# Linear attention in a four-layer kernel: where the state updates stand in TensorE's queue, and how the gate logits are laid out

## The chip, the core and the metric

One Trainium2 chip, one of its cores. The time is that of the device for one launch, in microseconds; a kernel's time is the median of several runs. The kernel is one program of four layers: softmax attention, a feed-forward layer, linear attention with its own feed-forward part, and a mixture of eight experts.

## The reference

The change lies in the linear layer (the third) and in the gate logits of the fourth. x has 8192 rows of 256 features.

```python
# linear attention: 8 sequences of 1024, H=16 heads of 64
Q = phi(h @ Wq); K = phi(h @ Wk); V = h @ Wv            # phi = elu + 1, per head
S = cumsum(K^T V over time);  z = cumsum(K over time)
out = (Q S) / max(Q z, 1e-6);  x = x + out @ Wo
x = x + gelu(layernorm(x) @ Wf1) @ Wf2
# then the experts' gate, on the layer's normed result x3
probs = softmax(x3 @ Wg)        # Wg is 256 x 8; top 2 of 8 experts per row, each expert with a capacity
```

## The kernel before, in words

The linear layer works through the rows in 16 groups of 512 (two groups to a sequence are named b, s; B = 8), each as four tiles j of 128 rows. In a group, in TensorE's order (function `group` in its block):

- q and k for all 16 heads, feature-major (`QK`, 16 units), products split in high and low parts.
- `score(g, 0)`, then the turn of the last group's result (`turn_last`, unit `T3`).
- eight units `KT` (L1611): k is transposed back to rows; ScalarE copies each to `kt` (L1764). Then `last_logits` (L1585), two units `L`: for each tile, x3^T as the weights (128 columns) and Wg as 8 moving columns. VectorE copies them to `lg` (L1957).
- 16 positions n, with j = n // 4 and g4 = n % 4, four heads each; two positions are a pair d = n // 2 (eight heads). At the head of an even n, `score(g, d + 1)` makes the scores of the next pair (L1511), which VectorE masks (L2055). Then the numerators of position n (L1635 with the state, L1640 with the masked scores) go to `psum_n`, VectorE makes the denominators (L2121, L2126), ScalarE divides (L1734). Behind an odd n stands the update of the pair, k^T v of eight heads, in `psum_u` (L1652); VectorE adds it to `state` (L2146). In position 7 (COUNT_AT) the counts of the routing (`counts`) go into the same bank, ahead of the update.
- `turn_o` (L1527) behind the odd position g4 = 1 of tiles 1, 2 and 3, and once at the end: the outputs are transposed, ScalarE and VectorE (`low_outputs`, L2078) keep the high and the low part.
- the output product, v of the next group, the second norm's turn, the feed-forward part.

A `Ring` is a set of PSUM banks: `wait_free` waits until a unit's slot was emptied, `wait_full` until it was filled, and each waits in order on its engine. `UP` is the ring of `psum_u` with a single slot; `NUM` and `A` have two, `G` (`psum_g`) three. On VectorE, position n runs: a piece of the next group's first norm (n in FIRST_NORMS = 2, 3, 4, 7, 8, 9), the mask of the next scores (even n), wait for numerators n, denominators with three pieces of routing of the group before between them, for an odd n the addition of the update, and for g4 = 2 of tiles 1 to 3 the low parts of two turned outputs. VectorE adds update d only after it has waited for the numerators of 2d + 1, which read the old state.

Between an odd position's numerators and the next pair the queue of TensorE reads today:

```python
if n % 2 == 1:
    UP.wait_free(pe, g, d)
    if n == COUNT_AT and not first:
        counts(g - 1)
    ... 8 matmuls into psum_u, kt[:, j, head] as weights, v_aug as moving ...
    last.then_inc(UP.full[0], 1)
```

Of the kernel before, what the change touches and what calls it, by code (L numbers as in the profile page):

```python
# [14 lines left out]
P = 128  # L15
# [24 lines left out]
G4 = 4  # L40
# [1117 lines left out]
def linear_layer(nc, ident, minus_half, spot, x2_dram, g1, be1, Wq, Wk, Wv, Wo, g2, be2, Wf1, Wf2, Wg,  # L1158
# [12 lines left out]

    LATE = 2
# [3 lines left out]
    ORDER = OWN[0:1] + OF_LAST[0:1] + OWN[1:2] + OF_LAST[1:2] + OWN[2:3] + OF_NEXT[0:1] + OWN[3:4] + OF_NEXT[1:2] + OWN[4:5] + OF_NEXT[2:3] + OWN[5:]  # L1176

# [21 lines left out]
    with ExitStack() as ctx:  # L1199
# [26 lines left out]
        wg = sb("l_wg", [P, CD, E])  # L1226
# [47 lines left out]
        lg = sb("l_logits", [P, G4, E])  # L1274
        t0 = sb("l_route", [P, 2, G4, E])
# [33 lines left out]
        with nc.Block() as block:  # L1309
# [16 lines left out]
            @block.vector  # L1326
            def _(dve):
                nc.vector.memset(v_aug[:, :, :, DH1:DV], 1.0).then_inc(filled, 1)
                nc.vector.tensor_copy(token[:, :], spot[:, :]).then_inc(filled, 1)
                dve.wait_ge(filled, 2)  # L1330
# [48 lines left out]

        def of_group(view, g):  # L1380
            return view[bass.ds(g, 1), :, :, :].rearrange("a p j d -> p (a j) d")
# [11 lines left out]
        with nc.Block() as block:  # L1393
            @block.sync
            def _(sp):
# [13 lines left out]
                for dst, w in ((raw_o[:, :, :], Wo), (raw_f[0], Wf1), (raw_f[1], Wf2), (wg[:, :, :], Wg)):  # L1409
# [38 lines left out]
            def _(pe):  # L1448
# [140 lines left out]

                def group(g, b, s, U, first, last_group):  # L1590
# [15 lines left out]
                    for j in range(G4):  # L1606
                        for half in range(2):
                            u = U["KT"] + 2 * j + half
                            G.wait_free(pe, g, u)
                            for m in range(4):  # L1610
                                last = nc.tensor.transpose(psum_g[:, G.slot(u), m * P:(m + 1) * P],  # L1611
                                                           kT[:, 4 * half + m, j * P:(j + 1) * P],
                                                           ident[:, :])
                            last.then_inc(G.full[G.slot(u)], 1)
                    if not first:
                        last_logits(g, U)

                    for u in range(U["KT"] + 8 - R, U["KT"] + 8):
                        G.wait_evacuated(pe, g, u)
# [3 lines left out]
                    for n in range(NCH):  # L1623
                        j, g4, d = n // NG, n % NG, n // 2
                        if n % 2 == 0 and d + 1 < NCH // 2:
                            score(g, d + 1)

# [17 lines left out]
                        if n % 2 == 1:  # L1645
                            UP.wait_free(pe, g, d)
                            if n == COUNT_AT and not first:
                                counts(g - 1)
                            for a in range(4):
                                for h2 in range(2):  # L1650
                                    h = (g4 - 1) * 4 + 2 * a + h2
                                    last = nc.tensor.matmul(  # L1652
                                        psum_u[64 * h2:64 * h2 + 64, a * DV:(a + 1) * DV],
# [1066 lines left out]
```

## Time and profile before

| | us |
|---|---|
| median of 3 runs | 4316.85 |
| lowest, highest | 4299.91, 4330.04 |
| the profiled execution | 4318.99 |
| its span | 4317.2 |

TensorE's time is given in matmuls whose starts are recorded and whose ends are modelled; weight loads (PEld) overlap them. A float32 matmul of the program shows as two in the trace, so the eight matmuls of an update are x16. In a timeline row, consecutive instructions of one line are merged: start, length to the end of the last, and in brackets the idle time of the engine ahead of it with what ended it. The next row can start before the former's end, since matmuls overlap.

### The profile page before, as it was taken

To read this page: it belongs to the slowest core of one execution; us is meant where nothing else is said; L and a number is where in the kernel's file an instruction comes from. 1 tells how busy PE (TensorE), PEld (TensorE's weight loads), DVE (VectorE), ACT (ScalarE), POOL (GpSimd) and SP (SyncE) were. 2 spreads that over 40 slices of the span, in tenths; PEclk is the share of its full clock that TensorE was granted. 3 is DMA by queue.
4 is the path that set the end of the run, shared out by engine and by line. 5 is a ranking of instruction groups with operands and counts; after the bars stand their busy time and mean duration, and the time that the engine had idled before them with its cause. 6 is when DMAs were issued, how large, how long until landed. Compare 5 with 4: busy or idle time off the path is not lost. (4 is left out here: it accounts for less than half of the span.)

```text
span 4317.2 us, 74158 instructions
## 1 busy us (share of the span) xinstructions
PE 3956.0 (92%) x28404; PEld 3029.1 (70%) x28404; DVE 2719.4 (63%) x7796; ACT 2118.8 (49%) x4002; POOL 1185.0 (27%) x1104
## 2 busy tenths in 40 slices
PE   5999999999996599999999999999999599999992
PEld 2344444444433488888888888888888599999992
DVE  4788788888882556565665555556565465555555
ACT  1566666666664354455454545445555233333323
POOL 3233343343332411121111111111111133333334
PEclk8899999999997799999999999999999799999996
DMA  3543433443430200000000000000000133333336
GB/s 72 93 95 65 85 90 65 85 92 63 75 80 20 78 16 21 21 26 26 24 21 17 20 16 21 12 18 19 19 19 33 48 66 65 63 72 66 69 62 186
DMA packets 176465, 227.02 MB, mean 53 GB/s; under 512 B 27292, under 2 KB 152571, under 8 KB 176112
## 3 DMA queue, kind: packets, MB, share of 16 engines
q1 hardware_dynamic: 148080, 185.86, 18.4%
q0 software_dynamic: 26736, 31.70, 4.8%
q8 instruction: 226, 3.70, 0.4%
q10 hardware_dynamic: 1296, 4.72, 0.3%
q14 instruction: 127, 1.04, 0.1%
HBM read 90.63 MB, written 87.05 MB: 41 GB/s over the span
## 5 line engine op out<-in xcount | busy, mean ns | idle before, releaser
L838 ACT ACTIVATE probs<-a_scores 128x1024 f32<-128x1024 f32 (+3 forms) x768 | 615.1, 811 | 329.3 <-PE a_scores L742 323.4
L996 DVE CUSTOM_DVE_ANT_0 a_scores<-a_scores,mask 128x384 f32<-128x384 f32 (+3 forms) x1024 | 480.6, 514 | 111.9 <-PE a_scores L728 106.4
L742 PEld LDWEIGHTS a_scores<-q_st,k_st 50*128 50x128 f32 x1536 | 147.3, 189 | 379.0 <-issue 236.6
L275 POOL TENSOR_TENSOR l_ln_rstd<-l_ln_ve,minus_half 128x4 f32<-128x4 f32 x80 | 83.9, 1049 | 1089.8 <-DVE l_ln_ve L248 1089.5
L1734 ACT ACTIVATE l_o<-l_num,l_den 128x64 f32<-128x64 f32 x960 | 221.3, 318 | 298.7 <-DVE l_den L2126 290.5
L999 DVE TENSOR_REDUCE mx<-a_scores 128x2 f32<-128x1024 f32 x256 | 310.5, 1223 | 83.5 <-PE a_scores L728 82.4
L742 PE MATMUL a_scores<-q_st,k_st 50*128 50x512 f32 (+3 forms) x1536 | 345.8, 448 | 9.9 <-DVE mx L996 4.3
L728 PE MATMUL a_scores<-k_st,q_st 48*128 48x512 f32 (+3 forms) x1536 | 304.7, 395 | 46.3 <-ACT probs L838 27.9
L762 PE MATMUL a_out<-probs,v_aug 128*32 128x512 f32 (+3 forms) x3072 | 340.9, 517 | 2.2 <-POOL probs L929 2.2
L929 POOL TENSOR_SCALAR_AFFINE_SELECT probs<-probs 128x512 f32<-128x512 f32 x256 | 162.9, 637 | 522.9 <-ACT probs L838 512.9
L2424 PE MATMUL e_out<-e_weights_hi,e_hT_hi 128*128 128x256 f32 x1088 | 303.8, 279 | 0.0
L2424 PE MATMUL e_out<-e_weights_hi,e_hT_lo 128*128 128x256 f32 x1088 | 303.8, 279 | 0.0
L2424 PE MATMUL e_out<-e_weights_lo,e_hT_hi 128*128 128x256 f32 x1088 | 303.7, 279 | 0.0
L2471 ACT ACTIVATE e_to_split<-e_hidden,e_b 128x384 f32<-128x384 f32 (+1 forms) x320 | 199.5, 624 | 197.7 <-PE e_hidden L2409 191.0
L1640 PE MATMUL l_num<-l_v,l_scores_kept 128*128 128x65 f32 x2048 | 284.6, 262 | 0.0
L1640 PEld LDWEIGHTS l_num<-l_v,l_scores_kept 128*128 128x128 f32 x2048 | 269.4, 192 | 0.0
L1749 ACT ACTIVATE l_o<-l_general 128x512 f32<-128x512 f32 x256 | 152.8, 597 | 224.5 <-PE l_general L1537 202.1
L2493 POOL DMA_INDIRECT expert_sums_scratch<-e_y,e_number x136 | 222.6, 1637 | 69.5 <-issue 36.3
L2409 PE MATMUL e_hidden<-e_rT_hi,e_weights_hi 128*128 128x384 f32 (+1 forms) x640 | 233.9, 366 | 0.0
L728 PEld LDWEIGHTS a_scores<-k_st,q_st 48*128 48x128 f32 x1536 | 152.7, 196 | 112.4 <-ACT probs L838 78.8
L2409 PE MATMUL e_hidden<-e_rT_hi,e_weights_lo 128*128 128x384 f32 (+1 forms) x640 | 230.9, 361 | 0.0
L2409 PE MATMUL e_hidden<-e_rT_lo,e_weights_hi 128*128 128x384 f32 (+1 forms) x640 | 230.8, 361 | 0.0
(268 smaller groups left out, 10325.3 us busy)
## 6 DMA issues: line engine op xcount, KB each, us to landing
q_st<-parts SPq DMA_DIRECT2D x192, 128.0 KB, 4.5
k_st<-parts SPq DMA_DIRECT2D x192, 128.0 KB, 6.2
expert_rows_scratch<-empty_row SPq DMA_DIRECT2D x34, 520.0 KB, 9.1
l_x<-x_scratch SPq DMA_DIRECT2D x32, 512.0 KB, 3.9
e_weights<-in_L_ffn_W_dram SPq DMA_DIRECT2D x16, 1024.0 KB, 6.8
e_rows<-expert_rows_scratch SPq DMA_DIRECT2D x24, 390.0 KB
e_rows<-expert_rows_scratch SPq DMA_DIRECT2D x16, 520.0 KB
x_in<-in_L_attn_x_dram SPq DMA_DIRECT2D x8, 1024.0 KB, 5.6
```

The lines of the kernel that those rows point to most:

```text
L728: last = nc.tensor.matmul(psum_r[:, R.slot(u), h2, 0:w], q_st[rows, 2 * hg + pair, j * P:(j + 1) * P], k_st[rows, 2 * hg + pair, k0:k1], s ...
L742: last = nc.tensor.matmul(psum_r[:, R.slot(u), h2, 0:w], k_st[rows, 2 * hg + pair, i * P:(i + 1) * P], q_st[rows, 2 * hg + pair, q0:q0 + w ...
L762: last = nc.tensor.matmul(psum_o[32 * h4:32 * h4 + 32, q0 - half * HALF:HALF], v_aug[:, i, h * DV0:h * DV0 + 32], probs[:, k % 3, h4, 0:w] ...
L838: nc.scalar.activation(probs[:, k % 3, 2 * pair:2 * pair + 2, 0:w], psum_r[:, R.slot(u), :, 0:w], ACT.Exp).then_inc(R.evacuated[R.slot(u)], 1)
L996: last = nc.vector.tensor_tensor_reduce(s, s, mask[:, HALF - w:HALF], 1.0, LEAST, ALU.add, ALU.max, out[:, h2, :])
L999: last = nc.vector.tensor_reduce(out.rearrange("p h a -> p (h a)"), psum_r[:, R.slot(u), :, 0:w], AX.X, ALU.max)
L1640: last = nc.tensor.matmul(psum_n[:, NUM.slot(n), h4 * DV:(h4 + 1) * DV], scores[:, d % 2, h2, p % 4, :], v_aug[:, j, 4 * g4 + h4, :], star ...
L1734: last = nc.scalar.activation(o[:, j % 2, head:head + DH1], psum_n[:, NUM.slot(n), h * DV:h * DV + DH1], ACT.Copy, scale=den[:, n % 2, 1, ...
L2409: last = nc.tensor.matmul(psum_h[:, HU.slot(u), 0:n * P], w1[a][:, e2, c, m * P:(m + 1) * P], rT[b][:, q % 2, c, 0:n * P], start=(k == 0), ...
L2424: last = nc.tensor.matmul(psum_y[:, s, (j - 2 * s) * D:(j - 2 * s + 1) * D], hT[a][:, q % 2, m, j * P:(j + 1) * P], w2[b][:, e2, m, :], st ...
L2471: nc.scalar.activation(whole[:, slot, 0:n], h, ACT.Gelu_apprx_tanh, bias=bias).then_inc(HU.evacuated[HU.slot(u)], 1)
L2493: nc.gpsimd.indirect_dma_start(out=sums_dram, out_offset=bass.IndirectOffsetOnAxis(ap=number[:, q % RING, j:j + 1], axis=0), in_=y[:, q % ...
```

## The change

It does two things. First, the update of pair d moves from behind the numerators of position 2d + 1 to the head of position 2d, behind `score(g, d + 1)` and ahead of the numerators of 2d; the counts move with it (n = 6 instead of 7). VectorE's order stays. Second, the logits are computed with Wg, padded with zeros to 32 columns, as the weights: four tiles of rows go to four column tiles of the array, result expert-major in one unit `LT`, which stands ahead of the last two units of k (now named `KE`). VectorE copies it to `lgT` (a part of the buffer of masked scores), TensorE transposes it in one unit `L`, and VectorE copies the 4 x 8 logits to `lg`. `wg` is cleared once by VectorE ahead of its load.

```diff
-    OWN = [("QK", NQK), ("KT", 8), ("O", 8), ("W", 2), ("T2", CD), ("F1", MF), ("F2", 2)]
+    OWN = [("QK", NQK), ("KT", 6), ("KE", 2), ("O", 8), ("W", 2), ("T2", CD), ("F1", MF), ("F2", 2)]
-    OF_LAST = [("T3", CD), ("L", 2)]
+    OF_LAST = [("T3", CD), ("LT", 1), ("L", 1)]
...
-        wg = sb("l_wg", [P, CD, E])
+        wg = sb("l_wg", [P, CD, EW])
+        lgT = scores[:, 1, 0, 0, :]
+                nc.vector.memset(wg[:, :, :], 0.0).then_inc(filled, 1)
...
                 def last_logits(r, U):
-                    for i in range(2):
-                        u = U["L"] + i
-                        G.wait_free(pe, r, u)
-                        for jj in range(2):
-                            j = 2 * i + jj
-                            for c in range(CD):
-                                last = nc.tensor.matmul(psum_g[:, G.slot(u), jj * E:(jj + 1) * E],
-                                                        nT2[:, c, j * P:(j + 1) * P], wg[:, c, :],
-                                                        start=(c == 0), stop=(c == CD - 1))
-                        last.then_inc(G.full[G.slot(u)], 1)
+                    u = U["LT"]
+                    G.wait_free(pe, r, u)
+                    for c in range(CD):
+                        G.wait_evacuated(pe, r, U["T3"] + c)
+                        for j in range(G4):
+                            last = nc.tensor.matmul(psum_g[EW * j:EW * j + EW, G.slot(u), 0:P],
+                                                    wg[:, c, :], nT2[:, c, j * P:(j + 1) * P],
+                                                    start=(c == 0), stop=(c == CD - 1),
+                                                    skip_group_check=True)
+                    last.then_inc(G.full[G.slot(u)], 1)
+
+                def turn_logits(r, U):
+                    u = U["L"]
+                    G.wait_evacuated(pe, r, U["LT"])
+                    G.wait_free(pe, r, u)
+                    nc.tensor.transpose(psum_g[:, G.slot(u), 0:P], lgT[:, :], ident[:, :]
+                                        ).then_inc(G.full[G.slot(u)], 1)
...
+                        if i == 6 and not first:
+                            last_logits(g, U)
...
                     if not first:
-                        last_logits(g, U)
+                        turn_logits(g, U)
...
                         if n % 2 == 0 and d + 1 < NCH // 2:
                             score(g, d + 1)
+                        if n % 2 == 0:
+                            UP.wait_free(pe, g, d)
+                            if n + 1 == COUNT_AT and not first:
+                                counts(g - 1)
+                            for a in range(4):
+                                for h2 in range(2):
+                                    h = g4 * 4 + 2 * a + h2
+                                    last = nc.tensor.matmul(
+                                        psum_u[64 * h2:64 * h2 + 64, a * DV:(a + 1) * DV],
+                                        kt[:, j, h * DH1:(h + 1) * DH1], v_aug[:, j, h, :],
+                                        start=True, stop=True, skip_group_check=True)
+                            last.then_inc(UP.full[0], 1)
...
-                        if n % 2 == 1:
-                            UP.wait_free(pe, g, d)
...
-                            last.then_inc(UP.full[0], 1)
```

VectorE's `keep_logits` has the two copies in place of its two of before, the first of 128 columns to `lgT`, the second of 4 x 8 to `lg`. The sum over c now waits for ScalarE's copies of `T3` itself.

## Rows read from the trace of the kernel before

**Rows 1.** The page: the span, and TensorE's and the other engines' busy time over it.

```profile
span 4317.2 us, 74158 instructions
...
PE 3956.0 (92%) x28404; PEld 3029.1 (70%) x28404; DVE 2719.4 (63%) x7796; ACT 2118.8 (49%) x4002; POOL 1185.0 (27%) x1104
```

**Rows 2.** Windows, one whole group: length, busy us of each engine, granted clock, DMA.

```profile
1984.44:2104.74 120.30, 117.74 (x945) 104.47 (x944) 70.42 (x213) 61.22 (x142) 20.26 (x19) 1.00 0.07 23
```

**Rows 3.** Timeline, TensorE: start us, us, work [idle before]; k to pair 1.

```profile
1974.89 3.92 PE L1611 MATMUL l_general<-ident,l_kT 128*128 128x128 f32 x32 [0.16 <-issue]
1978.64 1.95 PE L1585 MATMUL l_general<-l_wg,l_nT 128*128 128x8 f32 x16
1980.52 1.16 PE L1511 MATMUL l_scores<-l_qT,l_kT 64*128 64x128 f32 x16
...
1981.94 0.56 PE L1640 MATMUL l_num<-l_v,l_scores_kept 128*128 128x65 f32 x4
1982.33 0.44 PE L1635 MATMUL l_num<-l_state,l_qT 128*128 128x130 f32 x2
...
1983.95 0.56 PE L1640 MATMUL l_num<-l_v,l_scores_kept 128*128 128x65 f32 x4
1984.44 0.69 PE L1652 MATMUL l_update<-l_v,l_k 128*64 128x65 f32 x16
1985.05 1.16 PE L1511 MATMUL l_scores<-l_qT,l_kT 64*128 64x128 f32 x16
1986.14 0.49 PE L1635 MATMUL l_num<-l_state,l_qT 128*128 128x130 f32 x2
...
2104.69 0.69 PE L1652 MATMUL l_update<-l_v,l_k 128*64 128x65 f32 x16
```

**Rows 4.** Timeline, TensorE, same group: ends of pairs 3 and 4, last turn.

```profile
1998.56 0.56 PE L1640 MATMUL l_num<-l_v,l_scores_kept 128*128 128x65 f32 x4
...
2003.23 0.56 PE L1640 MATMUL l_num<-l_v,l_scores_kept 128*128 128x65 f32 x4
...
2006.45 0.49 PE L1635 MATMUL l_num<-l_state,l_qT 128*128 128x130 f32 x2
...
2019.83 1.06 PE L1527 MATMUL l_general<-ident,l_o 128*128 128x128 f32 x8 [1.08 <-ACT l_o L1734]
```

**Rows 5.** Timeline, VectorE, same group: behind the numerators of pair 0.

```profile
1984.54 0.16 DVE L2121 TENSOR_SCALAR l_den<-l_num 128x4 f32<-128x4 f32 x1 [0.63 <-PE l_num L1640]
...
1984.83 0.19 DVE L1984 TENSOR_TENSOR l_picked<-l_index,l_which 128x32 bf16<-128x32 f32 x1
...
1985.17 0.86 DVE L2146 TENSOR_TENSOR l_state<-l_state,l_update 64x260 f32<-64x260 f32 x2
```

**Rows 6.** Timelines of group 0: ScalarE, TensorE (two rows), VectorE.

```profile
1495.29 4.01 ACT L1764 COPY l_k<-l_general 128x512 f32<-128x512 f32 x8 [1.71 <-PE l_general L1611]
...
1499.50 1.16 PE L1511 MATMUL l_scores<-l_qT,l_kT 64*128 64x128 f32 x16 [0.97 <-ACT l_k L1764]
...
1517.55 0.56 PE L1640 MATMUL l_num<-l_v,l_scores_kept 128*128 128x65 f32 x4
...
1519.20 0.83 DVE L2146 TENSOR_TENSOR l_state<-l_state,l_update 64x260 f32<-64x260 f32 x2
```

**Rows 7.** Timeline, VectorE, the group of rows 3: pair 3, and the last position.

```profile
1997.82 0.16 DVE L2121 TENSOR_SCALAR l_den<-l_num 128x4 f32<-128x4 f32 x1 [0.20 <-PE l_num L1640]
...
2001.02 0.85 DVE L2146 TENSOR_TENSOR l_state<-l_state,l_update 64x260 f32<-64x260 f32 x2
...
2019.31 0.42 DVE L2129 TENSOR_TENSOR l_o<-l_num,l_den 128x256 f32<-128x256 f32 x1
```

**Rows 8.** Timeline, ScalarE, the same group: its copies of k.

```profile
1975.55 4.01 ACT L1764 COPY l_k<-l_general 128x512 f32<-128x512 f32 x8 [0.15 <-PE l_general L1611]
```

**Rows 9.** Timeline of TensorE and windows (clock is third from last), last group.

```profile
3345.58 0.55 PE L1496 MATMUL l_general<-l_wo_hi,l_hT_lo 128*128 128x256 f32 x1 [2.29 <-DVE l_hT_hi L2078]
...
3340.00:3350.00 10.00, 7.10 (x57) 6.71 (x57) 4.16 (x10) 2.08 (x7) 3.89 (x4) 0.83 0.06 19
```

More of the change, by code:

```diff
@@ L1604, in group @@
                         G.wait_evacuated(pe, g, u)
[L1606 to L1614, printed above, removed]
+                    for i in range(8):
+                        u, j, half = kt_unit(U, i), i // 2, i % 2
+                        if i == 6 and not first:
+                            last_logits(g, U)
+                        G.wait_free(pe, g, u)
+                        for m in range(4):
+                            last = nc.tensor.transpose(psum_g[:, G.slot(u), m * P:(m + 1) * P],
+                                                       kT[:, 4 * half + m, j * P:(j + 1) * P],
+                                                       ident[:, :])
+                        last.then_inc(G.full[G.slot(u)], 1)
                     if not first:
-                        last_logits(g, U)
-                    for u in range(U["KT"] + 8 - R, U["KT"] + 8):
-                        G.wait_evacuated(pe, g, u)
+                        turn_logits(g, U)
+                    for i in range(8 - R, 8):
+                        G.wait_evacuated(pe, g, kt_unit(U, i))
                     if s == 0:
@@ L1644, in group @@
                         last.then_inc(NUM.full[NUM.slot(n)], 1)
-                        if n % 2 == 1:
-                            UP.wait_free(pe, g, d)
[L1647 to L1653, printed above, removed]
-                                        kt[:, j, h * DH1:(h + 1) * DH1], v_aug[:, j, h, :],
-                                        start=True, stop=True, skip_group_check=True)
-                            last.then_inc(UP.full[0], 1)
                         if g4 == 1 and j > 0:
@@ L1687, in _ @@
                 turn_last(NGR - 1, NGR - 1, units_after)
-                for c in range(CD):
-                    G.wait_evacuated(pe, NGR - 1, units_after["T3"] + c)
                 last_logits(NGR - 1, units_after)
+                turn_logits(NGR - 1, units_after)
                 UP.wait_evacuated(pe, NGR - 1, NCH // 2 - 1)
@@ L1760, in group @@
                     for i in range(8):
-                        u = U["KT"] + i
-                        j, half = i // 2, i % 2
+                        u, j, half = kt_unit(U, i), i // 2, i % 2
                         G.wait_full(act, g, u)
@@ L1953, in keep_logits @@
                 def keep_logits(r, g, U):
[L1954 to L1960 removed]
+                    u = U["LT"]
+                    G.wait_full(dve, r, u)
+                    nc.vector.tensor_copy(lgT[:, :], psum_g[:, G.slot(u), 0:P]
+                                          ).then_inc(G.evacuated[G.slot(u)], 1)
+                    u = U["L"]
+                    G.wait_full(dve, r, u)
+                    nc.vector.tensor_copy(lg[:, :, :],
+                                          psum_g[:, G.slot(u), 0:P].rearrange(
+                                              "p (j e) -> p j e", j=G4)[:, :, 0:E]
+                                          ).then_inc(G.evacuated[G.slot(u)], 1)
+                    G.wait_evacuated(dve, r, u)
                 def over(t):
```

17 lines of the change are left out of this document (7 added, 10 removed).

## The prediction, made blind

> **What bounds the kernel now.** I read the page first, for the balance of the engines, then one group of the linear layer in the windows view, then the same group line by line in the timeline of TensorE and of VectorE. TensorE is busy for 92% of the whole span [rows 1]. The change lies in the linear layer, whose 16 groups follow one another every 120.3 us (the first updates of one start at 1984.44, of the next at 2104.69 [rows 3]). In such a group TensorE is busy for 117.7 of 120.3 us at a full clock, VectorE for 70.4 and ScalarE for 61.2 [rows 2]. So in this layer the path is TensorE's own queue: a microsecond by which it waits or works less in each group is worth up to 16 us. The largest of its few waits stands ahead of the last turn, 1.1 us [rows 4]. VectorE has room on average, but it does not run evenly, and it is its lateness at single places that will matter.
>
> **The order now.** A pair of positions d takes scores 1.09 us (1985.05 to 1986.14), the numerators of its two positions, and updates 0.61 us (1984.44 to 1985.05) [rows 3]. The update of pair d stands behind its numerators. VectorE adds it to the state about a microsecond or more later, while TensorE is at the next scores and numerators: the single bank of l_update is wanted again only a whole pair later, 4.5 us on. That is why no wait of TensorE for it is to be seen.
>
> **The change, edit 1: updates behind the scores.** The same 16 update matmuls are issued, so no work goes away. What changes is the dependence. VectorE may add update d to the state only when the numerators of pair d have read the old state (it still waits for those of position 2d+1 first), and update d+1 may overwrite the bank only after that addition. Update d+1 now stands right behind the scores of pair d+2, ahead of numerators 2d+2. So behind the last numerators of a pair, TensorE has only the scores (and a turn of o after pairs 2, 4 and 6) as cover, and then it waits for the addition. Everything is behind it in the queue: the next numerators do not need that wait, but stand behind the updates that do.
>
> The cover is the time from the end of the last numerators of a pair to the start of the next pair's numerators in the old order, less the update that lay in it. Pair 0: 1986.14 - (1983.95 + 0.56) - 0.61 = 1.02 us [rows 3]. With a turn in it, behind pair 4: 2006.45 - (2003.23 + 0.56) - 0.61 = 2.05 us [rows 4].
>
> The need is the time from the end of those numerators to the end of the addition. For a VectorE that is not behind: the denominators start 0.03 us after the numerators (1984.54 against 1984.51), the last small operation ahead of the addition starts at 1984.83, the next starts 0.10 us on, and the two additions take 0.86 us [rows 5]. That is 0.42 + 0.86 = 1.28 us. In the old order the addition began only at 1985.17, because it waited for the update matmuls; that wait goes, and I have left it out of the need.
>
> So pairs 0, 1 and 5, with a plain cover: 1.28 - 1.02 = 0.26 us, and 0.10 us until TensorE runs again. For that latency the nearest row is group 0, where ScalarE's last copy of k ended at 1499.30 and scores began at 1499.50 behind several waits [rows 6]; 0.2 us is the upper bound, zero the lower, and with one wait I take the middle. That makes 0.36 us for each of the three. Pairs 2 and 4 have 2.05 us of cover against 1.28: no wait. In pair 4 VectorE is late today (that pair's lateness follows from pair 3's), but in the new order TensorE itself will have waited for it one pair before.
>
> Pair 3 is the expensive one. VectorE does the gates, the low parts of two turned outputs and two statistics between the denominators of position 6 (1997.82) and the addition, which ends at 2001.02 + 0.85 = 2001.87, without an idle stretch in between [rows 7]. The numerators end at 1998.56 + 0.56 = 1999.12 [rows 4]: a need of 2.75 us. This chain begins when the numerators of position 6 are done, so it moves along with TensorE. The counts, which stood ahead of update 3, move with it in front of the numerators, so the cover is the plain one, 1.02 us. The wait: 2.75 - 1.02 + 0.10 = 1.83 us.
>
> Pair 6, with only a turn for cover, will show a wait of about 0.4 us that costs nothing: the last turn (2019.83) starts 0.1 us after VectorE's quotient (2019.31 + 0.42) [rows 4, 7], which hangs on ScalarE's and VectorE's queues, and TensorE had 1.1 us to spare there. By the same token moving the last update away from that place gains nothing. If that slack were not there it would cost 0.4 us a group.
>
> Sum of edit 1 in a full group: 3 x 0.36 + 1.83 = 2.91 us. In group 0 there is no routing: the addition ends at 1519.20 + 0.83 = 1520.03 against numerators that end at 1517.55 + 0.56 = 1518.11, a need of 1.92 and a wait of 1.92 - 1.02 + 0.10 = 1.00 us [rows 6]; that group gives 3 x 0.36 + 1.00 = 2.08 us, and I take the last group, where the statistics are missing, to be alike. In all 14 x 2.91 + 2 x 2.08 = 44.9 us.
>
> **Changes of form in the array.** Numerators use 128x128, scores 64x128 and updates 128x64. Four numerator matmuls are followed by the next numerators after 0.39 us but by updates after 0.49 us (1983.95 to 1984.44, against 1981.94 to 1982.33) [rows 3]: a change costs about 0.1 us. The new order has as many changes per pair as the old; a turn behind numerators needs none, where behind updates it needed one (pairs 2 and 4), and the counts now stand between two others (one more). Net about one change fewer: -0.1 us a group, -1.6 us in all. The pairs of neighbours scores-updates and updates-numerators do not occur in the trace; each could be 0.1 us cheaper or dearer, 8 times a group, which gives -13 to +13 us.
> The Trainium skill (TensorEngine Tiling (Array Packing), Key Properties) states that changing the tiling mode drains TensorE, and the 0.10 us above agrees. By it alone the two changes around the new logits would speak against the change, by about 0.2 us a group, and the order of the pairs would be neutral.
>
> **Edit 2: logits.** Removed: 16 matmuls in 1.88 us (1978.64 to 1980.52) [rows 3]. Added: 16 matmuls with 32 columns of weights and 128 moving, in four column tiles, ahead of the last two units of k, and one transpose. Their price does not occur: the nearest rows are the 16 of the updates (64 weight columns, 65 moving, 0.61 us) and the 16 of the scores (128 moving, 1.09 us). Below, a quarter of the old 1.88, 0.47 us. I take 0.68 us and 0.10 us for the change back, 0.78 us. But the old logits were also the cover for ScalarE's last copies of k: scores wait until those are done. ScalarE ends at 1975.55 + 4.01 = 1979.56, 0.75 us after the last transposes (1974.89 + 3.92 = 1978.81) [rows 3, 8]. With the logits gone from behind k, TensorE waits; group 0, which has no logits, shows it already: idle for 0.97 us ahead of scores [rows 6]. In the new order 0.68 us for the last copy after the last transposes, plus the 0.20 us latency of group 0, is 0.88 us; the single transpose lies in that. New: 0.78 + 0.88 = 1.66 us against 1980.52 - 1978.81 = 1.71 us old. Gain 0.05 us a group, 0.8 us in all; with the bounds of the matmul price, +0.3 to -0.3 us a group. VectorE's two copies (128 columns, then 32) take the place of two of the old kind, behind which nothing but its next mask waits, and that needs scores which TensorE has not begun. The new memset of wg, once, is under 1 us before anything waits. No DMA is added or moved.
>
> **Sum.** 44.9 - 1.6 - 0.8 = +42.5 us on the profiled span of 4317.2 us [rows 1], 4359.7 us. That execution took 4318.99 us with its 1.8 us around the span, against a median of 4316.85 us in the runs, which is 2.1 us less: the two differences cancel, and I predict a median of 4360 us.
>
> **Rivals.**
> (a) *The wait for the bank stays small* (0.12). VectorE could catch up by itself, because the additions no longer wait for late updates and the counts come earlier. For it: VectorE is busy for only 70 of 120 us. Against it: the chain of pair 3 has no idle stretch and hangs on the numerators. If only the three waits of 0.36 us stayed and half of pair 3's: 16 x 2.0 = 32 less the 2.4 above, 4347 us; with none at all 4315 us. The case lies between, at 4330 us.
> (b) *Faster* (0.04). If neither scores-updates nor updates-numerators costs a change, 8 pairs x 0.2 x 16 = 26 us go, and logits at 0.47 us give another 5: 4286 us, provided that the additions are never waited for. It decides only if the waits are under 31/16 = 1.9 us a group, about pair 3's alone, and a cheaper change in front of an update that waits gains nothing. Against it: all rows of VectorE's chain.
> (c) *The clock falls* (0.12). The granted clock was 1.00 through the layer's full groups, but in the last group, after TensorE had stood still for 2.29 us, the window around it has 0.83 of the clock, half speed (1.2 GHz) for a third of it [rows 9]. The new waits of 1.8 us in pair 3 come near. If each group lost 3.4 us of half speed, 1.7 us of work, that is 27 us more: 4387 us.
> (d) *As forecast* (0.72), with its own range of 4340 to 4380 us from the bounds on changes of form (13 us either way), on latency (0.1 us x 4 x 16 = 6 us) and on logits (5 us).
>
> **From this the numbers.** Range 4325 to 4390 us: it leaves out (b), half of (a), and the upper edge of (c). A difference of about 1% is what a measurement can tell here, and 1% over the median is 4360 us, right at the forecast: slower by over 1% takes half of (d) less a little and all of (c), 0.48; within 1% the rest of (d) and (a), 0.48; faster 0.04.
>
> **What would show it.** Right: TensorE's rows for updates name VectorE's l_state as releaser, once a group for about 1.8 us and three times for 0.3 to 0.4, plus a free one of 0.4 us; group period 120.3 + 2.8 = 123.1 us; no wait of VectorE for l_update; scores of pair 1 idle for about 0.7 to 0.9 us behind ScalarE's l_k; clock 1.00. Wrong: an unchanged period, updates that start right behind the scores, or new logits above 1.1 us.

## The result: 4348.65 us, and the profile after

| | before | after |
|---|---|---|
| median, us | 4308.41 | 4348.65 |
| lowest to highest | 4299.91 to 4330.04 | 4339.38 to 4359.23 |
| after / before, 95% interval | | 1.0084 (1.0054 to 1.0114) |
| span of the profiled execution | 4317.2 | 4337.6 |

The changed kernel is 0.8% slower, 40 us by the medians. The median of before is 4308.41 us with a fourth run; the forecast started from 4316.85, the median of three. The two profiled spans differ by only 20 us, but the layers ahead of the linear layer took 15 us less in the profile of after, and what follows it 5 us less. From the first scores of group 0 to the last turn of group 15 it is 1850.0 us before and 1890.2 after: the 40 us lie in the linear layer. Windows of the stretch ahead of the linear layer and of the layer, before and then after (the clock is third from last):

```profile
0.00:1492.21 1492.21, 1305.72 (x8028) 622.21 (x8029) 1099.23 (x3213) 863.59 (x1265) 539.61 (x584) 0.92 0.38 77
1492.21:3342.22 1850.01, 1808.47 (x14635) 1606.42 (x14635) 1086.99 (x3266) 939.98 (x2191) 311.92 (x290) 1.00 0.06 20
```

```profile
0.00:1477.58 1477.58, 1289.30 (x8029) 615.86 (x8029) 1098.71 (x3214) 863.80 (x1265) 539.45 (x584) 0.94 0.38 77
1477.58:3367.81 1890.23, 1790.42 (x14650) 1577.37 (x14650) 1084.69 (x3267) 943.75 (x2191) 314.51 (x290) 1.00 0.06 20
```

Ahead of the linear layer TensorE has the same matmuls in both; there the clock was 0.92 in the one profile and 0.94 in the other. Such differences outside the linear layer are a part of the scatter of all times below, so the lengths in the layer decide where a few microseconds matter.

The page, and the windows of one whole group, from its first update to the next group's (columns as in [rows 2]):

```profile
span 4337.6 us, 74222 instructions
...
PE 3917.3 (90%) x28420; PEld 2988.6 (69%) x28420; DVE 2716.9 (63%) x7797; ACT 2123.2 (49%) x4002; POOL 1186.0 (27%) x1104
```

```profile
1975.98:2098.86 122.88, 116.48 (x945) 102.52 (x943) 70.27 (x213) 61.45 (x141) 20.66 (x19) 1.00 0.07 23
```

A group took 120.30 us [rows 2] and takes 122.88; TensorE is busy for less of it (116.5 against 117.7), so the time went into waiting. TensorE's waits in that group (total us, times, longest):

```profile
PE l_update L1650 <- DVE l_state L2164: 2.8, 5, 1.7
PE l_general L1534 <- ACT l_o L1749: 1.2, 1, 1.2
PE l_scores L1518 <- ACT l_k L1778: 0.8, 1, 0.8
```

The first and the third line are new. TensorE's timeline of the group, the rows that answer to [rows 3] and [rows 4]:

```profile
1969.45 2.94 PE L1627 MATMUL l_general<-ident,l_kT 128*128 128x128 f32 x24 [0.16 <-issue]
1972.32 0.65 PE L1591 MATMUL l_general<-l_nT,l_wg 128*32 128x128 f32 x16
1972.89 1.09 PE L1627 MATMUL l_general<-ident,l_kT 128*128 128x128 f32 x8
1973.82 0.27 PE L1602 MATMUL l_general<-ident,l_scores_kept 128*128 128x128 f32 x1
1974.89 1.16 PE L1518 MATMUL l_scores<-l_qT,l_kT 64*128 64x128 f32 x16 [0.80 <-ACT l_k L1778]
1975.98 0.69 PE L1650 MATMUL l_update<-l_v,l_k 128*64 128x65 f32 x16
1976.60 0.49 PE L1663 MATMUL l_num<-l_state,l_qT 128*128 128x130 f32 x2
...
1979.42 1.16 PE L1518 MATMUL l_scores<-l_qT,l_kT 64*128 64x128 f32 x16
1980.83 0.69 PE L1650 MATMUL l_update<-l_v,l_k 128*64 128x65 f32 x16 [0.25 <-DVE l_state L2164]
...
1984.27 1.16 PE L1518 MATMUL l_scores<-l_qT,l_kT 64*128 64x128 f32 x16
1985.75 0.69 PE L1650 MATMUL l_update<-l_v,l_k 128*64 128x65 f32 x16 [0.32 <-DVE l_state L2164]
...
1994.84 1.16 PE L1518 MATMUL l_scores<-l_qT,l_kT 64*128 64x128 f32 x16
1997.71 0.69 PE L1650 MATMUL l_update<-l_v,l_k 128*64 128x65 f32 x16 [1.71 <-DVE l_state L2164]
...
2006.56 1.16 PE L1518 MATMUL l_scores<-l_qT,l_kT 64*128 64x128 f32 x16
2007.95 0.69 PE L1650 MATMUL l_update<-l_v,l_k 128*64 128x65 f32 x16 [0.23 <-DVE l_state L2164]
...
2010.91 0.56 PE L1668 MATMUL l_num<-l_v,l_scores_kept 128*128 128x65 f32 x4
...
2012.67 0.69 PE L1650 MATMUL l_update<-l_v,l_k 128*64 128x65 f32 x16 [0.33 <-DVE l_state L2164]
...
2017.42 1.06 PE L1534 MATMUL l_general<-ident,l_o 128*128 128x128 f32 x8 [1.24 <-ACT l_o L1749]
...
2090.01 1.16 PE L1518 MATMUL l_scores<-l_qT,l_kT 64*128 64x128 f32 x16
```

The updates of pairs 1, 2, 4, 6 and 7 wait for VectorE's addition of the pair before; those of 3 and 5, with a turn of o ahead of them, do not. The prediction named the same waits by the pair whose addition is late, so its pairs 0, 1, 3, 5 and 6 are these. VectorE's timeline behind pair 3's first numerators, answering to [rows 7]:

```profile
1994.40 1.28 DVE L2096 TENSOR_TENSOR l_hT_hi<-l_general,l_hT_lo 128x512 fp32r<-128x512 f32 x2
1995.60 0.74 DVE L231 BATCH_NORM_STATS2 l_ln_stats<-l_a 128x6 f32<-128x256 f32 x2
1996.26 0.15 DVE L2139 TENSOR_SCALAR l_den<-l_num 128x4 f32<-128x4 f32 x1
...
1996.81 0.85 DVE L2164 TENSOR_TENSOR l_state<-l_state,l_update 64x260 f32<-64x260 f32 x2
```

The low parts and the statistics run ahead of the last denominators; the addition ends at 1997.66 and TensorE starts 0.05 us later, at 1997.71.

### The profile page after: what moved, and what is told of

It is laid out like the page before. It is cut to its first block and busy times, and to the rows that moved or that the text cites. A ratio compares the mean times of both kernels' runs of the same rounds, so it can differ in the third digit from the quotient of the medians.

```text
span 4337.6 us, 74222 instructions
## 1 busy us (share of the span) xinstructions
PE 3917.3 (90%) x28420; PEld 2988.6 (69%) x28420; DVE 2716.9 (63%) x7797; ACT 2123.2 (49%) x4002; POOL 1186.0 (27%) x1104
## 3 DMA queue, kind: packets, MB, share of 16 engines
q14 instruction: 127, 1.04, 0.1%
## 5 line engine op out<-in xcount | busy, mean ns | idle before, releaser
L1663 PE MATMUL l_num<-l_state,l_qT 128*128 128x130 f32 x1024 | 232.0, 308 | 0.0
```

The lines of the kernel that those rows point to most:

```text
L1663: nc.tensor.matmul(psum_n[:, NUM.slot(n), p2 * 2 * DV:(p2 + 1) * 2 * DV], qT[:, p, j * P:(j + 1) * P], state[:, p, :], start=True, stop=Fa ...
```

## The experiments

Waits are given by the pair whose updates wait. "Period" is the time between the same instruction of successive full groups. Each ratio is against runs of the kernel before made beside that experiment, and experiments made together ran on one chip: e1, e2, e7 and e9 on a first, e10, e5, e11 and e3 on a second, e13, e8 and e12 on a third, e14 on a fourth. Where experiments of different chips are compared, the ratios are used.

**e1: the updates alone, logits as before**

```diff
+                        if n % 2 == 0:
+                            UP.wait_free(pe, g, d)
...
                         NUM.wait_free(pe, g, n)
...
-                        if n % 2 == 1:
-                            UP.wait_free(pe, g, d)
...
```

The counts and the update matmuls go with each wait, as in the change.

> The kernel before with edit 1 alone: updates behind the scores, logits in their old form. Theory (TensorE waits for the addition): TensorE waits at the updates of pairs 1, 2, 4 and 6 for 0.25, 0.32, 1.7 and 0.23 us as in the changed kernel, and for pair 7 for 0.33 us at no cost; the period of a group is 120.3 + 2.8 = 123.1 us, the time about 42 us (1.0%) over the kernel before. Rival (the new logits, with the wait for ScalarE's last copies of k, carry the loss): the period stays under 121.3 us and the time within 15 us of the kernel before.

Measured: 4393.22 us, ratio 1.0185 (1.0166 to 1.0204), twice the loss that was expected. The waits are the expected ones to 0.01 us (0.25, 0.32, 1.71, 0.23, 0.33). But the period is 123.5 us in only three of the full groups and 126.7 or 128.2 in eleven. Windows of 10 us around the long wait, first in e1, then in the changed kernel (the clock is third from last):

```profile
1888.00:1898.00 10.00, 8.29 (x64) 7.70 (x60) 7.14 (x32) 3.19 (x14) 0.00 (x0) 0.67 0.06 22
```

```profile
1994.00:2004.00 10.00, 8.29 (x107) 7.61 (x106) 9.05 (x40) 4.68 (x18) 0.38 (x1) 1.00 0.16 52
```

TensorE is equally busy, but e1 gets 64 matmuls through and the changed kernel 107. The timeline of e1 there:

```profile
1890.45 0.69 PE L1634 MATMUL l_update<-l_v,l_k 128*64 128x65 f32 x16 [1.71 <-DVE l_state L2146]
...
1892.69 0.95 PE L1652 MATMUL l_num<-l_v,l_scores_kept 128*128 128x65 f32 x4
1893.44 0.74 PE L1647 MATMUL l_num<-l_state,l_qT 128*128 128x130 f32 x2
```

Four numerators take 0.75 us to the next instead of 0.39: half the clock (1.2 GHz), beginning about 1 us after the wait. This is rival (c), in a version that differs from the changed kernel only in the logits. The groups of undisturbed clock take 3.2 us more than before, not the 2.8 expected (48 us over the layer, not 42), and about 40 us more come from the clock (eight groups with 3.2 us, three with 4.8).

**e2: the logits alone, updates as before**

```diff
-                        if n % 2 == 0:
-                            UP.wait_free(pe, g, d)
...
+                        if n % 2 == 1:
+                            UP.wait_free(pe, g, d)
...
```

Counts and update matmuls are back in their old place.

> The changed kernel with the updates put back behind the numerators, so edit 2 alone. Theory: the new logits take 0.65 us in place of 1.88, but scores of pair 1 then stand still for 0.8 us behind ScalarE's last copy of k; from the start of the transposes of k to those scores 5.4 us in place of 5.6; period 120.1 us, time 3 us (0.1%) under the kernel before, which can't be told from none. No wait at any update. Rival (logits carry the loss): period over 121.5 us.

Measured: 4289.06 us, ratio 0.9947 (0.9928 to 0.9965): faster, by more than expected. The period is 119.67 us, no wait at any update. From the start of the transposes of k to scores 1 it is 5.42 us against 5.63 (expected), and a further 0.38 us lies in the rest of the group, which this edit does not touch (e11). The linear layer is 9 us shorter, 15 x 0.6. The other 11 us of the median lie outside it. The mean granted clock was 0.9618 over e2's five executions and 0.9593 over the eight of the kernel before beside it; that difference times 4300 us is an estimate of 11 us. So edit 2 is a small gain, and the loss is edit 1's.

**e7: wait for ScalarE's copies of k behind the scores**

```diff
                     if not first:
                         turn_logits(g, U)
-                    for i in range(8 - R, 8):
-                        G.wait_evacuated(pe, g, kt_unit(U, i))
...
                         if n % 2 == 0:
+                            if n == 0:
+                                for i in range(8 - R, 8):
+                                    G.wait_evacuated(pe, g, kt_unit(U, i))
                             UP.wait_free(pe, g, d)
```

> The changed kernel with TensorE's wait for ScalarE's copies of k moved from ahead of scores 1 to ahead of the first update, which is the first to read them. Theory (the cover that the old logits gave is what is missing): the idle 0.8 us ahead of scores 1 goes, as scores (1.09 us) cover the last copy; period 122.9 - 0.8 = 122.1 us, time 12 us (0.3%) under the changed kernel and 27 us (0.6%) over the kernel before; the waits at updates stay as they are. Rival (the time is lost in the changes between forms of matmul): the idle stretch goes but the period falls by less than 0.3 us.

Measured: 4361.96 us, ratio 1.0113 (1.0091 to 1.0135), where 12 us less than the changed kernel were expected. The intervals of the two ratios overlap, but in the profiles the linear layer takes 1903.9 us, 14 us more than in the changed kernel. The stretch behaves as expected: scores 1 start right behind the transpose, without idle time, the waits at the updates are unchanged, and in the groups of undisturbed clock the period is 122.1 us. In eight others it is 125.3 us, with the clock at 1.2 GHz for 6.8 us behind the 1.71 us wait, as in e1. A part was mended and the clock took back more than the part was worth.

**e9: old updates, logits behind all of k**

```diff
-                        if i == 6 and not first:
-                            last_logits(g, U)
...
                     if not first:
-                        turn_logits(g, U)
-
-                    for i in range(8 - R, 8):
-                        G.wait_evacuated(pe, g, kt_unit(U, i))
+                        last_logits(g, U)
...
-                        if n % 2 == 0:
-                            UP.wait_free(pe, g, d)
...
+                        if n == 0 and not first:
+                            turn_logits(g, U)
...
+                        if n % 2 == 1:
+                            if n == 1:
+                                for i in range(8 - R, 8):
+                                    G.wait_evacuated(pe, g, kt_unit(U, i))
+                            UP.wait_free(pe, g, d)
```

The diff is against the changed kernel; the update matmuls and the counts go with their wait, and `OWN`, `OF_LAST` and `ORDER` follow.

> Updates in their old place; the new logits behind all eight units of k, their transpose behind scores 1, and the wait for ScalarE's copies of k ahead of the first update. Theory: 1.88 us of old logits become 0.65 plus 0.1 to 0.2 for the transpose, with no wait of TensorE at all between the transposes of k and the numerators; period 120.3 - 1.1 = 119.2 us, time 16 us (0.4%) under the kernel before. Rival (something else, such as VectorE's copies ahead of the mask of pair 1, comes in the way): numerators of position 2 wait for the mask, and the period stays at 120 us or more.

Measured: 4282.00 us, ratio 0.9937 (0.9912 to 0.9962), period 118.80 us (119.2 expected; the 0.3 to 0.4 us of e11 account for the difference). TensorE's timeline shows the stretch without a wait:

```profile
1953.92 3.92 PE L1625 MATMUL l_general<-ident,l_kT 128*128 128x128 f32 x32 [0.16 <-issue]
1957.76 0.65 PE L1591 MATMUL l_general<-l_nT,l_wg 128*32 128x128 f32 x16
1958.34 1.16 PE L1518 MATMUL l_scores<-l_qT,l_kT 64*128 64x128 f32 x16
1959.43 0.33 PE L1602 MATMUL l_general<-ident,l_scores_kept 128*128 128x128 f32 x1
1959.60 0.39 PE L1648 MATMUL l_num<-l_state,l_qT 128*128 128x130 f32 x2
```

From the start of the transposes of k to the first numerators it is 4.42 + 1.26 = 5.68 us here (1953.92 to 1959.60), 5.42 + 1.09 = 6.51 us in e2 and 5.63 + 1.09 = 6.72 us before [rows 3]. So the narrow logits gain 1.04 us in this stretch once nothing waits behind the transposes, and 0.21 us where scores wait for ScalarE's copies.

**e10: e1 with VectorE's low parts behind the addition**

```diff
-                        if g4 == 2 and j > 0:
+                        if j > 0 and g4 == (3 if j < G4 - 1 else 2):
                             low_outputs(g, U, range(2 * j - 2, 2 * j))
```

> Updates behind the scores with old logits, and VectorE's low parts of two turned outputs moved from ahead of position 4j+3 to behind its addition (tiles 1 and 2). In the version without this move the clock fell to 1.2 GHz in 11 of 15 full groups, for 6.8 to 10.2 us each, about 1 us after the 1.7 us wait of pair 4's updates had ended. Theory A (the long wait brings the clock down, and the clock cost about 40 of that version's 84 us): that wait falls to about 0.75 us, the clock stays at 1.00 through all groups, the period is 123.5 - 1.0 = 122.5 us in every group, and the time is 35 to 40 us over the kernel before, ratio near 1.008. Theory B (the clock falls for another reason, for instance VectorE's load or the whole group's share of work): the wait shrinks but the clock still falls in several groups, ratio 1.013 or more.

Measured: 4351.58 us, ratio 1.0093 (1.0060 to 1.0127), as theory A said. (The full groups are 14, so its "11 of 15" is 11 of 14.) The waits of TensorE that changed:

```profile
1993.17 0.69 PE L1634 MATMUL l_update<-l_v,l_k 128*64 128x65 f32 x16 [0.51 <-DVE l_state L2146]
...
1999.02 0.69 PE L1634 MATMUL l_update<-l_v,l_k 128*64 128x65 f32 x16 [0.37 <-DVE l_state L2146]
```

Pair 4 waits for 0.51 us in place of 1.71; pair 5, which did not wait, now waits for 0.37, as the low parts now lie ahead of pair 4's addition, which it waits for. The period is 122.6 us in every full group, and the clock over 1700 us of the layer is 1.00 where e1 had 0.97:

```profile
1600.00:3300.00 1700.00, 1635.31 (x13099) 1446.61 (x13098) 973.44 (x2954) 844.84 (x1951) 289.83 (x271) 1.00 0.06 19
```

```profile
1600.00:3300.00 1700.00, 1624.74 (x12781) 1440.01 (x12779) 955.53 (x2905) 828.64 (x1921) 285.67 (x265) 0.97 0.06 20
```

The move saves 0.9 us a group on the path, 13 us in all, and about 40 us by the two ratios (1.0185 and 1.0093): the rest is the clock. e1 and e10 ran on different chips, so this alone doesn't exclude that the chip has a part in the fall. The chip alone doesn't bring the clock down: on e1's chip e2 and e9, without the long wait, show no full group with a fallen clock.

**e5: the same move in the changed kernel** (the diff of e10)

> The changed kernel with the same move of VectorE's low parts behind the addition. Theory: the wait at pair 4's updates falls from 1.7 to about 0.75 us, those of pairs 1 and 2 stay at 0.25 and 0.32 us; period 122.85 - 0.95 = 121.9 us, clock 1.00 throughout, time 15 us under the changed kernel, ratio to the kernel before about 1.005. Rival (the lateness only moves on): the updates of pair 5 or 6 wait by as much more, and the period stays at 122.8 us.

Measured: 4347.07 us, ratio 1.0071 (1.0048 to 1.0094). The waits at pairs 4 and 5 are about those of e10, the period 122.1 us (121.9 expected). Rival and theory share it: 1.2 us leave pair 4, 0.4 come back at pair 5. The gain against the changed kernel, 0.75 us x 15 = 11 us, is inside the scatter of the medians; the ratio was expected near 1.005. The clock had not fallen in the changed kernel, so this run says nothing of what brings it down.

**e13: e7 and e5 together**

> The changed kernel with the wait for ScalarE's copies of k moved behind scores 1 (in that version the clock fell in 8 groups, after the 1.7 us wait of pair 4's updates) and VectorE's low parts behind the addition. Theory A (the clock fell because of that long wait): pair 4's wait falls to 0.5 us, the clock stays at 1.00 in all groups, period 122.1 - 0.85 = 121.25 us, ratio to the kernel before 1.003 to 1.005. Theory B (the clock fell for want of the old waits elsewhere, or by the state of the chip): it falls in several groups again and the ratio stays over 1.008.

Measured: 4317.89 us, ratio 1.0027 (1.0008 to 1.0047), period 121.2 us in every full group, clock 1.00. e7 minus the long wait is 0.86% faster by the ratios (1.0113 and 1.0027), about 37 us. The path accounts for 0.9 x 15 = 13 of them and e7's eight slow groups for about 3.2 x 8 = 26. That fits theory A a second time, again across two chips: on this chip the changed kernel, with its wait of 1.71 us, shows no fall either (e12), and e7 did not run on it.

**e3: half of the addition left out**

```diff
-                            for h2 in range(2):
+                            for h2 in range(1):
...
                                 st = state[rows, 2 * g4 - 2:2 * g4 + 2, cols]
```

> The changed kernel with only the first of the two additions of each update to the state (the state of every second head is left out, so the numerators are those of another function). The addition takes 0.43 us in place of 0.86. Theory (TensorE waits for the end of the addition): every wait at an update shrinks by 0.43 us, those of pairs 1, 2, 6 and 7 to nothing and that of pair 4 from 1.71 to 1.28 us; starts of the updates of pairs 0 to 4 lie 21.73 - 0.32 - 0.39 - 0.43 = 20.6 us apart; period 122.85 - 1.4 = 121.4 us. Rival (the gaps are the array's changes of form, drawn as waits): they stay as they are.

One execution took 4323.29 us. All waits of 0.33 us and less are gone and pair 4's is 0.44 us shorter:

```profile
1976.85 0.69 PE L1650 MATMUL l_update<-l_v,l_k 128*64 128x65 f32 x16
...
1992.90 0.69 PE L1650 MATMUL l_update<-l_v,l_k 128*64 128x65 f32 x16 [1.27 <-DVE l_state L2164]
```

From the updates of pair 0 (1972.32) to those of pair 4 it is 20.6 us, the expected figure, against 21.7. The gaps are waits for the end of the addition and nothing else. The period is 121.4 us in the groups of undisturbed clock, as expected. In four full groups and in group 0 the clock fell for 3.4 us behind the last turn, ahead of which TensorE now stands still for 1.64 us.

**e8: updates between the two positions of a pair**

```diff
-                        if n % 2 == 0:
+                        if n % 2 == 1:
                             UP.wait_free(pe, g, d)
-                            if n + 1 == COUNT_AT and not first:
+                            if n == COUNT_AT and not first:
...
-                                    h = g4 * 4 + 2 * a + h2
+                                    h = (g4 - 1) * 4 + 2 * a + h2
```

> The changed kernel with the updates of a pair between the numerators of its two positions. Scores and the first position's numerators (1.09 + 1.35 us) now cover the addition. Theory (the cover decides): no wait at the updates of pairs 1, 2, 6 and 7, and at pair 4 1.7 - 1.35 = 0.4 us; but each pair has four changes of form instead of three, at 0.1 to 0.2 us each, 0.8 to 1.6 us a group; period between 120.3 and 121.5 us, ratio 1.000 to 1.008. Rival (the order itself, not the cover, costs time): waits of 0.2 us or more remain at every pair's updates.

Measured: 4316.81 us, ratio 1.0023 (1.0005 to 1.0042), no wait at any update; with numerators of a position as cover, even pair 4's is gone. A pair takes 4.67 us where it took 4.53 [rows 3]: 0.14 us for the additional change of form. The clock fell for 3.4 us in seven groups (group 0 and six full ones), here behind another stretch, the one ahead of the last turn:

```profile
2019.57 1.79 PE L1534 MATMUL l_general<-ident,l_o 128*128 128x128 f32 x8 [1.69 <-ACT l_o L1749]
```

In the changed kernel the same turn waits for 1.24 us and takes 1.06.

**e11: the kernel before with Wg in 32 columns, and no other change**

```diff
-        wg = sb("l_wg", [P, CD, E])
+        wg = sb("l_wg", [P, CD, EW])
...
-                                                        nT2[:, c, j * P:(j + 1) * P], wg[:, c, :],
+                                                        nT2[:, c, j * P:(j + 1) * P], wg[:, c, 0:E],
```

> The kernel before with l_wg held in 32 columns instead of 8 and nothing else, so every buffer allocated after it lies 192 bytes per partition further on. From the last turn of o to the next group's first scores the kernel before takes 72.95 us, both versions with the new logits 72.55, and the version with moved updates alone 72.95. Theory (place in memory): 72.55 us here, period 120.25 - 0.4 = 119.85 us, time 6 us (0.15%) under the kernel before. Rival (the new order of ring units or logits does it): 72.95 us and no difference.

Measured: 4315.24 us, ratio 1.0008 (0.9987 to 1.0030): no difference in the time. In the trace the stretch is shorter, as the first theory said:

```profile
2016.30 1.06 PE L1528 MATMUL l_general<-ident,l_o 128*128 128x128 f32 x8 [1.07 <-ACT l_o L1735]
...
2088.88 1.16 PE L1512 MATMUL l_scores<-l_qT,l_kT 64*128 64x128 f32 x16
```

72.58 us from the last turn to the next group's first scores, against 72.97 before (2019.83 [rows 4] to 2092.80) and 72.59 after (2017.42 to 2090.01). It builds up in steps of 0.03 us over the output product and the feed-forward part, with the same waits in both. That it comes from where buffers lie is shown only as far as this: nothing else was changed, and e1 and e10, which keep the narrow Wg, show 72.95 us. It would be 6 us over the layer, less than this measurement resolves.

e11 also shows one fall of the clock, for 6.8 us from 2098 on, with no long wait ahead of it. Windows of the 13 us ahead of the fall, and of a stretch around it:

```profile
2085.00:2098.00 13.00, 12.84 (x106) 10.83 (x104) 5.84 (x13) 9.77 (x18) 1.89 (x1) 1.00 0.13 42
2095.00:2110.00 15.00, 15.00 (x146) 14.36 (x144) 8.38 (x33) 4.61 (x18) 0.00 (x0) 0.77 0.00 1
```

So in this layer the clock can also fall without a long wait of TensorE ahead of it.

**e12: the changed kernel once more**

> The changed kernel once more, profiled anew, on the same chip as the two others. Its profiled execution had a clock of 1.00 in all full groups, though the wait at pair 4's updates was 1.7 us as in the two versions whose clock fell. Theory A (such a wait brings the clock down only by chance of when it comes): period 122.85 us in every group or, in some, 3 us more with the clock at 1.2 GHz for 6.8 us behind pair 4's wait; ratio 1.008 to 1.013. Theory B (this kernel is never hit): period 122.85 us in all groups and ratio 1.008 to 1.009.

Measured: 4344.88 us, ratio 1.0082 (1.0052 to 1.0111), the same as before, with a period of 122.7 to 123.1 us and the clock at 1.00 in all full groups, for all that pair 4's updates wait for 1.71 us. What spares the changed kernel a fall that e1 and e7 suffer is open: two profiles of it show none, and the granted clock, as a mean over a whole execution, was 0.957 to 0.963 in nine executions of it and 0.950 to 0.954 in the four of e1. The full groups with a fallen clock: none before, none after, 11 of 14 with e1, 8 with e7, six with e8, four with e3, none once the long wait of e1 and e7 is gone (e10, e13), none in e2, e5, e9 and e14. The one fall of e11 lies where one group ends and the next begins.

**e14: e9 with the last turn earlier**

```diff
-                        if g4 == 2 and j > 0:
+                        if g4 == 2 and 0 < j < G4 - 1:
                             low_outputs(g, U, range(2 * j - 2, 2 * j))
-                    low_outputs(g, U, range(6, 8))
+                    low_outputs(g, U, range(4, 8))
+                    add_update(g, NCH // 2 - 1)
```

The diff is against e9. `add_update` is VectorE's addition, which the last pair now makes here and no longer in its position.

> The version with old updates and the new logits behind k (ratio 0.994), with one move more on VectorE: the low parts of the third tile's outputs go from ahead of the last denominators to behind the last quotient, and the last addition behind all low parts. The last turn waited for that quotient; TensorE stood still for 1.1 us ahead of it. Theory: the turn now waits for ScalarE's division of position 14 instead, about 0.8 us earlier, and everything behind it moves along; period 118.8 - 0.8 = 118.0 us, time 12 us (0.3%) less than that version, ratio 0.990 to 0.992. Rival (the place is held by ScalarE or the low parts all the same): the turn starts earlier but the output product does not, and the period stays at 118.8 us.

Measured: 4263.79 us, ratio 0.9909 (0.9884 to 0.9934), period 118.0 us. The last turn waits for 0.36 us in place of 1.1:

```profile
1991.06 1.21 PE L1534 MATMUL l_general<-ident,l_o 128*128 128x128 f32 x8 [0.36 <-ACT l_o L1749]
```

This version keeps the old place of the updates and is 0.9% faster than the kernel before and, by the two ratios, 1.7% faster than the changed one.

## Why the prediction was right, and where not

Forecast: 4360 us, +43 us or +1.0%, within 1% and slower by over 1% equally likely. Measured: 4348.65 us, +40 us, +0.84%; of the 11 us under the forecast, 8 are the median of before, which is now 4308.41 us and not 4316.85. The mechanism (d) is the one that happened; e1, e2 and e3 show that it is. Term by term, for the one full group shown:

| term | forecast | measured |
|---|---|---|
| waits at updates on the path | +2.91 | +2.79 |
| one more update on the path | not seen | +0.61 |
| changes of form | -0.10 | -0.19 |
| logits with the wait for k | -0.05 | -0.19 |
| rest of the group | 0 | -0.38 |
| sum | +2.76 | +2.64 |
| period | +2.8 | +2.6 |

- *The waits.* An unhindered update starts 1.09 us after its scores. The rows give 1980.83 - 1979.42 - 1.09 = 0.32 us, and in the same way 0.39, 1.78 and 0.30: 2.79 us. Forecast 3 x 0.36 and 1.83. Need against cover, with the chain of small operations read from the old trace, was the right account. The latency taken as 0.10 us is 0.05 to 0.06.
- *The step that failed.* "The same 16 update matmuls are issued, so no work goes away": true, but one update changed sides. Before, the updates of pairs 6 and 7 stood between the numerators of pair 6 and the last turn, in time that VectorE and ScalarE set; now only that of pair 7 does. That stretch is as long as before, as forecast: 2017.42 - (2010.91 + 0.56) = 5.95 us, and 2019.83 - (2013.32 + 0.56) = 5.95 us, from this row of the kernel before and [rows 4]:

```profile
2013.32 0.56 PE L1640 MATMUL l_num<-l_v,l_scores_kept 128*128 128x65 f32 x4
```

  The prediction drew from this that moving the last update "gains nothing". It should have drawn that it costs: the stretch keeps its length with one update less in it, and that one, 0.61 us, comes in at the front, between scores 1 (1974.89) and the first numerators (1.71 us later, where it was 1.09). e1, with the old logits, bears this out: 2.79 + 0.61 - 0.19 = 3.21 us, and its undisturbed groups take 3.2 us more than before.
- *Changes of form.* From the first numerators to the end of pair 6's it was 2013.88 - 1981.61 = 32.27 us (1981.61 is 1.09 us behind 1980.52 [rows 3]) and is 2011.47 - 1976.60 = 34.87; less the waits 32.08. So the order is 0.19 us cheaper, at the turns of o: in e3, whose updates of pairs 1 and 2 don't wait, such a pair takes 4.53 us as it did before. The Trainium skill (TensorEngine Tiling (Array Packing), Key Properties) says that a change of tiling mode drains TensorE; e8, with one change more per pair, measures it at 0.14 us.
- *Logits.* The new matmuls take 0.57 us (1972.32 to 1972.89) against 0.68, and the wait for ScalarE's copies came as foretold, 0.80 us. From the start of the transposes of k to scores 1 it is 5.44 us in this group (5.42 in most) against 5.63. The 0.68 us from the last transposes to the end of the last copy had no row behind it, as [rows 3, 8] give 0.75; measured is 0.68 (1973.59 + 1.07 = 1974.66, against 1972.89 + 1.09 = 1973.98):

```profile
1973.59 1.07 ACT L1778 COPY l_k<-l_general 128x512 f32<-128x512 f32 x2 [0.43 <-PE l_general L1627]
```

- *Pair 6's own wait* was free, as forecast, and TensorE's rows show the waits where the forecast put them: 0.23 to 0.32 us where 0.3 to 0.4 were named, 1.71 for about 1.8, 0.33 for the free one of 0.4.
- *The rest of the group* was not foreseen: 0.38 us from the place of buffers (e11).
- *Rival (c)* had 0.12. It did not come in the changed kernel, but it came in two versions that differ from it by under 1 us a group, and cost them 26 to 40 us.

That the sum came so close is in part luck, as the errors cancel: an update too few (0.61) against logits, changes of form and the place of buffers (0.61 together).

## What to carry to other kernels

When an instruction moves ahead in a queue, look for the buffer it writes and for who empties it last: the cover shrinks to what still stands between the two, and the price is need minus cover at each place, largest where the emptying engine has other work in front. A work item that moves out of a stretch whose length another engine sets is not moved for nothing: it becomes work on the path. A wait at which TensorE stands still for well over a microsecond should be judged by what the clock may do behind it, too: shortening such a wait went with about 40 and 37 us less here in the two kernels whose clock had fallen, where the path alone accounts for 13, and with no more than the path gives (11 us) in the kernel whose clock had not. Why the clock falls behind such a wait in some kernels and not in another is open.

## What the runs showed of the hardware that was not expected

- Behind a standstill of 1.71 us the clock fell to 1.2 GHz for 6.8 to 10.2 us in 11 of 14 full groups of one kernel and 8 of another, and in none of a third with the same wait at the same place in the group; in e8 it fell for 3.4 us behind 1.69 us of standstill in seven groups, group 0 among them. In e3 it fell for 3.4 us in four full groups and group 0, behind 1.64 us ahead of the last turn. In e5, e10 and e13, where the longest standstill is 1.24 us, it fell in no full group. It also fell once, for 6.8 us, in e11, where TensorE never waited for an update and was busy for 12.84 of the 13 us ahead of the fall.
- Sixteen matmuls of 128 moving columns with 32 columns of weights, in four column tiles, take 0.57 us to the next instruction, where the 16 matmuls of 8 moving columns with 128 columns of weights took 1.88. The transposes of k, with 128 columns of weights and 128 moving, took 3.75 us for 32 (1974.89 to 1978.64 [rows 3]): 0.117 us each, as much as the logits with 8 moving columns. So at 128 columns of weights the moving ones, 8 or 128, made no difference.
- The same matmuls ran 0.5% faster (72.58 us in place of 72.97) after a buffer allocated ahead of theirs had grown by 192 bytes per partition.
